# Eight Wq slices behind the x tiles, four x buffers, and six slices on Q's first 512 tokens

## The diff under test

- Wq has eight buffers instead of four. Slices 0 to 6 are each asked for when x tile 1 to 7 has landed, slice 7 right behind; a later slice when the units of the slice eight before it are done.
- x has four buffers instead of three; the fourth lies in space that SG uses later.
- Q's units: six slices on the first 512 tokens, the same six on the second, then slice by slice. The transpositions of tiles 4 to 7 come behind units 1, 2, 4 and 5, those of tiles 8 to 15 two units later than before.
- ScalarE takes a square root of a constant at its start; both Exp activations come behind tile 7. The orders of VectorE and ScalarE follow.
- The four loads of the first WK go with slices 12 to 15 instead of 8 to 11; the first WV is asked for after 24 units instead of 32.

```diff
-NXF = 3
+NXF = 4
+NWQ = 8
+NQ0 = 6
-        xf = [at(f"xf{i}", (128, D), F32, R1_O + 8192 * i) for i in range(NXF)]
+        xf = [at(f"xf{i}", (128, D), F32, R1_O + 8192 * i if i < 3 else SG_O) for i in range(NXF)]
-        WQ = [at(f"WQ{i}", (128, D), BF16, R3_O + 4096 * i) for i in range(4)]
+        WQ = [at(f"WQ{i}", (128, D), BF16, R3_O + 4096 * i) for i in range(NWQ)]
...
         def q_unit(u):
-            if u < 8:
-                return u % 4, u // 4
-            return 4 + (u - 8) // 2, u % 2
+            if u < 2 * NQ0:
+                return u % NQ0, u // NQ0
+            return u // 2, u % 2
         def q_units_to(dq):
-            return 5 + dq if dq < 4 else 2 * dq + 2
+            return NQ0 + 1 + dq if dq < NQ0 else 2 * dq + 2
...
-            load_x(1)
-            load_x(2)
-            for i in range(3, 8):
+            for i in range(1, NXF):
+                load_x(i)
+            for i in range(NXF, 8):
                 E.wait_ge(sem["xnd"], i - NXF + 1)
                 load_x(i)
...
             for i in range(8, TT):
-                E.wait_ge(sem["q_mm"], 5 + 2 * (i - 8))
+                E.wait_ge(sem["q_mm"], 6 + 2 * (i - 8))
...
-            for dq in range(4):
-                load_q(dq)
             E.memset(epsc[:, :], EPS_LN).then_inc(sem["cst"], 1)
...
-            for dq in range(4, KC):
-                E.wait_ge(sem["q_mm"], q_units_to(dq - 4))
+            for dq in range(NWQ):
+                if dq < 7:
+                    E.wait_ge(sem[f"x{(dq + 1) % NXF}_in"], 16 * ((dq + 1) // NXF + 1))
                 load_q(dq)
-                if dq == 4:
+            for dq in range(NWQ, KC):
+                E.wait_ge(sem["q_mm"], q_units_to(dq - NWQ))
+                load_q(dq)
+                if dq == NWQ:
                     E.wait_ge(sem["exp"], 2)
...
-                if 8 <= dq < 12:
-                    load_k(0, dq - 8)
-            E.wait_ge(sem["q_mm"], NU)
+                if dq >= 12:
+                    load_k(0, dq - 12)
+            E.wait_ge(sem["q_mm"], q_units_to(11))
...
-            E.wait_ge(sem["c_in"], 16)
-            E.activation(out=decf[:, :], in_=cst[:, C_POS:C_POS + TT], func=AF.Exp,
-                         scale=-1.0 / SEQ).then_inc(sem["exp"], 1)
+            E.wait_ge(sem["cst"], 1)
+            E.sqrt(out=warm[:, :], in_=epsc[:, :])
             normalise(0)
...
             trans_out(3)
-            for u in range(4):
-                normalise(4 + u)
-                q_out(u)
-                trans_out(4 + u)
+            normalise(4)
+            q_out(0)
+            normalise(5)
+            q_out(1)
+            trans_out(4)
+            normalise(6)
+            q_out(2)
+            trans_out(5)
+            q_out(3)
+            normalise(7)
+            q_out(4)
+            trans_out(6)
+            q_out(5)
+            trans_out(7)
+            E.wait_ge(sem["c_in"], 16)
+            E.activation(out=decf[:, :], in_=cst[:, C_POS:C_POS + TT], func=AF.Exp,
+                         scale=-1.0 / SEQ).then_inc(sem["exp"], 1)
...
             scales(0)
+            E.wait_ge(sem["c_in"], 16)
             E.tensor_copy(out=idb[:, :], in_=idf).then_inc(sem["idb"], 1)
...
-            stats(4)
-            scales(4)
-            for i in range(5, 8):
+            for i in range(4, 7):
                 stats(i)
                 scales(i)
-                trans_out(i - 1)
+            trans_out(4)
+            stats(7)
+            trans_out(5)
+            scales(7)
+            trans_out(6)
             trans_out(7)
...
-            for u in range(4):
+            for u in range(6):
                 q(u)
-                transposes(4 + u)
+                if u in (1, 2, 4, 5):
+                    transposes({1: 4, 2: 5, 4: 6, 5: 7}[u])
...
-            for u in range(4, NU):
+            for u in range(6, NU):
                 q(u)
-                if u >= 11 and u % 2 and u < 27:
-                    transposes(8 + (u - 11) // 2)
+                if u >= 13 and u % 2 and u < 29:
+                    transposes(8 + (u - 13) // 2)
```

More of the change, by code:

```diff
@@ L30 @@
     ["c_in", "pos_in", "bk_in", "bv_in", "wk_in", "wv_in"]
-    + [f"x{i}_in" for i in range(NXF)] + [f"wq{i}_in" for i in range(4)]
+    + [f"x{i}_in" for i in range(NXF)] + [f"wq{i}_in" for i in range(NWQ)]
     + [f"ws{i}_in" for i in range(2)] + [f"wo{i}_in" for i in range(KC)]
@@ L73, in build_program @@
         QO = at("QO", (128, KC * TOWN), BF16, QO_O)
-        xf = [at(f"xf{i}", (128, D), F32, R1_O + 8192 * i) for i in range(NXF)]
-        xn = [at(f"xn{i}", (128, D), BF16, R1_O + 8192 * NXF + 4096 * i) for i in range(2)]
+        xf = [at(f"xf{i}", (128, D), F32, R1_O + 8192 * i if i < 3 else SG_O) for i in range(NXF)]
+        xn = [at(f"xn{i}", (128, D), BF16, R1_O + 24576 + 4096 * i) for i in range(2)]
         x2T = at("x2T", (128, KC * TOWN), BF16, R1_O)
@@ L99, in build_program @@
             ("sd", (128, TT), F32, 64), ("rstd", (128, TT), F32, 64), ("nmr", (128, TT), F32, 64),
-            ("r12", (128, 8), F32, 32), ("epsc", (128, 1), F32, 32), ("ks", (128, 4), F32, 32),
+            ("r12", (128, 8), F32, 32), ("epsc", (128, 1), F32, 32), ("warm", (128, 1), F32, 32), ("ks", (128, 4), F32, 32),
             ("maxg", (128, KC + 1), F32, 96), ("s11r", (1, 130), F32, 544), ("s11c", (128, 1), F32, 32),
@@ L110, in build_program @@
         cst, idb, decf, mv, sd, rstd, nmr = (misc[k] for k in ("cst", "idb", "decf", "mv", "sd", "rstd", "nmr"))
-        r12, epsc, ks, maxg, s11r, s11c, gsc, ones = (
-            misc[k] for k in ("r12", "epsc", "ks", "maxg", "s11r", "s11c", "gsc", "ones"))
+        r12, epsc, warm, ks, maxg, s11r, s11c, gsc, ones = (
+            misc[k] for k in ("r12", "epsc", "warm", "ks", "maxg", "s11r", "s11c", "gsc", "ones"))
         idf = cst[:, C_ID:C_ID + 128]
@@ L278, in load_q @@
             def load_q(dq):
-                E.dma_start(out=WQ[dq % 4][:, :], in_=ap["wq"][dq * 128:(dq + 1) * 128, :]
-                            ).then_inc(sem[f"wq{dq % 4}_in"], 16)
+                E.dma_start(out=WQ[dq % NWQ][:, :], in_=ap["wq"][dq * 128:(dq + 1) * 128, :]
+                            ).then_inc(sem[f"wq{dq % NWQ}_in"], 16)
             def load_k(dt, j):
@@ L390, in act_prog @@
             trans_out(3)
-            for u in range(4):
-                normalise(4 + u)
-                q_out(u)
-                trans_out(4 + u)
+            normalise(4)
[15 more added lines that the diff above has]
+                         scale=-1.0 / SEQ).then_inc(sem["exp"], 1)
             E.wait_ge(sem["pos_in"], 16)
             E.activation(out=epsd[:, :], in_=epsd[:, :], func=AF.Exp, scale=1.0 / SEQ).then_inc(sem["exp"], 1)
-            for u in range(4, 10):
+            for u in range(6, 12):
                 q_out(u)
-            for s in range(5, KC):
-                if s <= 12:
-                    normalise(s + 3)
+            for s in range(6, KC):
+                if s <= 13:
+                    normalise(s + 2)
                 q_out(2 * s)
                 q_out(2 * s + 1)
-                if s <= 12:
-                    trans_out(s + 3)
+                if s <= 13:
+                    trans_out(s + 2)
             E.wait_ge(sem["r12"], 2)
@@ L693, in q @@
                 dq, tt = q_unit(u)
-                E.wait_ge(sem[f"wq{dq % 4}_in"], 16 * (dq // 4 + 1))
+                E.wait_ge(sem[f"wq{dq % NWQ}_in"], 16 * (dq // NWQ + 1))
                 bank_wait(u)
                 for kc in range(KC):
-                    m = E.matmul(out=pm[u % 4][:, :], lhsT=WQ[dq % 4][:, kc * 128:(kc + 1) * 128],
+                    m = E.matmul(out=pm[u % 4][:, :], lhsT=WQ[dq % NWQ][:, kc * 128:(kc + 1) * 128],
                                  rhs=XT[:, kc * SEQ + tt * 512:kc * SEQ + (tt + 1) * 512],
```

## The computation

```python
xn = (x - mean) / sqrt(var + 1e-5)                 # x: (4, 2048, 2048)
Q = relu(xn @ Wq.T + bq) * decay                   # 16 heads of 128, decay = exp(-pos / n)
K = relu(xn @ Wk.T + bk) * decay
V = xn @ Wv.T + bv
KV, Ksum = K^T V, K.sum(tokens)                    # for each head
s = (Q @ KV) / (Q @ Ksum + 1e-6) @ Wo.T + bo
xn2 = layernorm(xn) * ln_weight + ln_bias
g = silu(xn2 @ sign(W).T * max|W| * gamma + beta)
out = x + s * g
```

## Where the time went without the edit

| | us |
|---|---|
| time, median of 3 | 865.82 |
| profiled execution, its own time | 865.51 |
| its span, slowest core (cores 860.4 to 864.0) | 864.0 |
| TensorE matmul busy in the span | 811.1 (94%) |
| first transposition, first Q matmul | 15.43, 39.92 |

### Its profile

How to read it: one execution, slowest core, us unless ns; L and a number is a source line. 1 busy time by engine, 2 the same in 40 slices (tenths; PEclk the granted TensorE clock), 3 DMA queues, 4 the chain that set the end, 5 groups by cost and what they waited for, 6 DMA issues and landing times.

```text
span 864.0 us, 11026 instructions; the slowest of 8 cores (860.4 to 864.0 us)
## 1 busy us (share of the span) xinstructions
PE 811.1 (94%) x4034; PEld 384.9 (45%) x4115; DVE 420.3 (49%) x495; ACT 234.7 (27%) x296; POOL 38.6 (4%) x73
## 2 busy tenths in 40 slices
PE   0489999999999999999999999999998999999997
PEld 0244544454444444444444444444443444444443
DVE  3551353021591366445574537462847877444443
ACT  3482545122211121111211111211143444480000
POOL 1001100000100000000000000000010000300000
PEclk9999999999999999999999999999999999999999
DMA  8858997060330651813716436002048452999541
GB/s 207 236 99 175 236 234 136 1 97 1 53 58 1 94 154 58 173 72 87 163 67 132 112 110 110 1 7 91 2 123 202 163 195 97 172 249 232 186 162 74
DMA packets 26068, 104.13 MB, mean 121 GB/s; under 512 B 2464, under 2 KB 6688, under 8 KB 19872
## 3 DMA queue, kind: packets, MB, share of 16 engines
q0 software_dynamic: 13056, 33.56, 25.5%
q1 hardware_dynamic: 12960, 69.86, 24.4%
HBM read 128.57 MB, written 8.39 MB: 159 GB/s over the span
## 4 chain that ended last, share of the span: by engine, by line
PE 87%; DMA 4%; DVE 3%; ACT 3%; issue 2%; another core or an unknown queue 0%; DVEq 0%; ACTq 0%; SPq 0%; POOLq 0%
PE pm L762 25%; PE pm L781 25%; PE pm L872 13%; PE pm L697 9%; PE pm L793 9%; PE kvp L733 2%; DMA xf<-x 2%; ACT xn L347 1%; PE kvp L793 1%; PE pt L680 1%; DMA WQ<-wq 1%; DMA m_cst<-consts 1%; DVE m_bst L464 1%; PE pt L718 1%; DVE m_dd L492 1%
## 5 line engine op out<-in xcount | busy, mean ns | idle before, releaser
L781 PE MATMUL pm<-WV,XT 128*128 128x512 bf16 x1000 | 228.2, 379 | 1.3
L762 PE MATMUL pm<-WK,XT 128*128 128x512 bf16 x1004 | 222.4, 379 | 1.1
L762 PEld LDWEIGHTS pm<-WK,XT 128*128 128x128 bf16 x1024 | 100.0, 98 | 119.9
L781 PEld LDWEIGHTS pm<-WV,XT 128*128 128x128 bf16 x1024 | 98.3, 98 | 110.5
L697 PE MATMUL pm<-XT,WQ 128*128 128x512 bf16 x498 | 113.4, 383 | 4.5 <-DVE XT L478 3.2
L492 DVE RECIPROCAL m_dd<-m_dd 128x512 f32<-128x512 f32 x32 | 107.3, 3352 | 3.3
L414 ACT ACTIVATE KS<-m_Kt,m_decf 128x512 bf16<-128x512 f32 x64 | 46.0, 721 | 194.9 <-DVE m_Kt L587 194.9
L872 PE MATMUL pm<-QO,XT 128*128 128x512 bf16 x438 | 96.5, 379 | 0.5
L587 DVE TENSOR_TENSOR m_Kt<-pm,m_bkB 128x512 f32<-128x512 f32 x64 | 43.8, 688 | 100.4 <-PE pm L762 99.7
L421 ACT CAST m_Vx<-pm 128x512 bf16<-128x512 f32 x64 | 37.7, 589 | 189.2 <-PE pm L781 185.8
L697 PEld LDWEIGHTS pm<-XT,WQ 128*128 128x128 bf16 x512 | 49.9, 99 | 62.8 <-issue 6.8
(11 more groups left out here) (89 smaller groups left out, 479.1 us busy)
## 6 DMA issues: line engine op xcount, KB each, us to landing
xf<-x SPq DMA_DIRECT2D x16, 1024.0 KB, 11.2
WM<-ws SPq DMA_DIRECT2D x16, 1024.0 KB, 5.7
WS<-ws SPq DMA_DIRECT2D x16, 1024.0 KB, 5.0
WQ<-wq POOLq DMA_DIRECT2D x16, 512.0 KB, 16.2
WK<-wk POOLq DMA_DIRECT2D x16, 512.0 KB, 16.5
WV<-wv POOLq DMA_DIRECT2D x16, 512.0 KB, 13.0
xres<-xT SPq DMA_DIRECT2D x16, 512.0 KB, 10.2
yT<-outF SPq DMA_DIRECT2D x16, 512.0 KB, 3.3
```

The lines of the kernel that those rows point to most:

```text
L762: m = E.matmul(out=pm[u % 4][:, :], lhsT=XT[:, kc * SEQ + tc * 128:kc * SEQ + (tc + 1) * 128], rhs=WK[:, kc * 512:(kc + 1) * 512], start=( ...
L781: m = E.matmul(out=pm[u % 4][:, :], lhsT=XT[:, kc * SEQ + tc * 128:kc * SEQ + (tc + 1) * 128], rhs=WV[:, kc * 512:(kc + 1) * 512], start=( ...
```

## On the chip

New time over old: 0.9939, so faster.

The changed kernel took 860.43 us (median of 4, 860.06 to 862.06), against 866.12 us (865.42 to 866.74) of the kernel before on the same chip. The ratio is 0.9939, with a 95% interval of 0.9927 to 0.995: 5.7 us faster.

What follows compares the result with a forecast made beforehand. TensorE was taken to bound the kernel nearly throughout, except its first 40 us, so an earlier Q start moves the end. 865.8 - 7.6 (earlier start) - 1.2 (gaps behind it) = 857.0 us, range 853.0 to 861.5.

Steps and rivals of the forecast that it cites:

- the forecast range: Time of the whole changed kernel: 853.0 to 861.5 us around 857.0; faster 0.91, same 0.04, slower 0.05.
- the mechanism forecast: Before Q: Wq slices asked for behind the x tiles leave four tiles landed by roughly 20 us, so Q starts earlier.
- The forecast start: First Q matmul on TensorE: near 32.3 us instead of 39.92, from quicker tile steps and a sooner first tile.
- a first tile that comes sooner: Kernel start: with no slice beside it and no Exp table before the square root, the first tile comes some 1.8 us sooner.
- three tile steps: Between first and fourth transposition: the tile chain sets the pace, 5.0 us a step instead of 6.9, saving 5.8 us.
- the last term, the gaps behind the start: TensorE gaps after Q starts: the six-slice order gives back about 1 us, 1.2 in the sum.
- its way to slower: Q units three to six: held-back slices arrive late; three waits cost 20 us, giving 878 us; thought unlikely, slower 0.05.
- the engine time in front of the first unit: Before the first Q unit: about 29 us of DMA time holds four tiles, one slice and most of four more transfers.
- The forecast gain: Whole kernel: 865.8 us less 7.6 for the earlier Q start and 1.2 for the gaps, giving 857.0 us.

## Looking back

### Why the prediction was right, and where it was not

The time, 860.43 us, lies in the forecast range, and the mechanism forecast is the one that paid: Wq slices asked for behind the x tiles let the first four tiles land sooner, and Q starts sooner. The forecast start was 32.3 us, the measured one 32.40 instead of 39.92, a gain of 7.5 us. With the first four slices asked for at the start again, Q started at 38.4 to 39.7 us and the kernel took 863.2 us.

That the start was hit to 0.1 us is in part luck. The forecast added 1.8 us from a first tile that comes sooner and 5.8 us from three tile steps of 5.0 us instead of 6.9; measured were 1.3 us, 5.4 us, and 0.8 us between the fourth transposition and Q, for which the sum had no term. The steps, 5.1 us on average, were 5.8, 4.4 and 5.2: the chain of waits goes back to the landing of the second tile at 12.8 us, so the first step was paced by DMA and not by the tile chain. With the first Exp back at ScalarE's start the first transposition came 1.4 us later, Q 0.9 us later on the slowest core, and the kernel was not slower (859.3 us); but there the slowest cores stood for a late slice (below), which hides what an earlier start is worth. And the fourth x buffer, to which the forecast gave no term, is needed for the early start on every core. With the slices asked for behind the tiles in the kernel before, which has three x buffers, the fourth tile took 12 us to land on the slowest core, Q started at 38.4 us, and the kernel took 863.7 us. With three buffers in the changed kernel, and the broadcast loads moved so that no slice is late, Q started at 37.0 us on the slowest core instead of 32.6, and the kernel took 860.2 us instead of 855.9.

The step that failed is the last term, the gaps behind the start: about 1 us (1.2 in the sum) given back by the order that takes six Wq slices on the first 512 tokens before the second 512. It was mis-sized in both directions. The order with its buffers is worth more: with the first four slices asked for at the start, where nothing waits for a slice, the kernel was 3.7 us faster than before although Q started no sooner. But in the changed kernel this part did not give back 1 us, it lost. On the slowest core the time from the first to the last Q matmul grew from 129.2 to 131.8 us (32.4 to 164.2): the sixth slice, asked for at 39.60 us, landed 17.25 us later, TensorE stood 2.99 us for it, and the 16 matmuls behind took 6.50 us at half the clock instead of 3.62. That is 5.9 us. 131.8 - 5.9 = 125.9, 3.3 us less than before (2.2 and 2.5 us less in the two runs in which no slice was late, with the four slices at the start and with the broadcast loads moved). So the sum for the slowest cores is 7.5 + 3.3 - 5.9 = 4.9 us, the difference of their spans, 864.0 - 859.1.

The forecast had this as its way to slower, late slices at units three to six, and thought it unlikely from the engine time in front of the first unit (about 29 us). That sum left out the broadcast loads of the position row and of the two biases, which come behind the eighth x tile and now run while slices four to six are under way. They are the cause of the late slice: asked for behind the next x tile instead, the sixth slice landed 10.3 to 11.3 us after its request on the eight cores and not 13.7 to 17.2, no core waited for it, the clock stayed full there, and the kernel took 855.9 us. So the main cause of the 5.7 us is the earlier start of Q, 7.5 us, with 3.3 us from the order of units and its buffers; up to 5.9 us of both were lost again on the slowest core to a slice held up by 1 MB of broadcast loads. The forecast gain was 8.8 us, the spans fell by 4.9: the 3.9 us between are the loss of 5.9, less the 2.1 that the order gave above its term, and 0.1 at the start.

By the Trainium skill, page "DMA: Bandwidth & Descriptors", section "Queues, rings and completion order", each DMA engine takes turns among the queues that have work, a packet at a time. The trace agrees: from 45.5 to 57.0 us of the changed kernel's slowest core the software queue (the slices) and the hardware queue (the broadcast rows) moved 234 and 235 packets of the profile, though they had 76.4% and 25.2% of the engines' time. No run here shows whether a packet of the profile is a packet of that page. In this case a transfer in one queue was paid for by the other, whichever of the two TensorE waited for.

### What to carry to other kernels

When the DMA engines are full, as they were here from 45.5 to 57 us, the order of requests decides what the compute engine waits for. List every transfer that is in flight before the late one is needed, the small broadcast rows too, and move those needed much later behind it. A buffer that seems spare may be what keeps a queue from asking too late, and its worth may show only after the next wait is gone: with the broadcast loads where the change left them three x buffers took 860.7 us and four 860.4, with those loads moved 860.2 and 855.9. On several cores look at the slowest: the wait here was 0.5 us on one core and 3.0 on another, and the 3.0 set the time.

### What the runs showed of the hardware that was not expected

On the slowest core the broadcast loads cost the other queue more than their own share. The DMA queues of core 1, 45.5 to 57.0 us, in the changed kernel and then with the broadcast loads moved away (packets, MB, share of 16 engines):

```profile
q0 software_dynamic: 234, 0.83, 76.4%
q1 hardware_dynamic: 235, 0.54, 25.2%
```

```profile
q0 software_dynamic: 481, 1.74, 98.3%
q1 hardware_dynamic: 4, 0.02, 0.6%
```

The hardware queue had 25% of the engines' time, but the slices' bytes fell by half: 0.83 MB in 76.4% of 11.5 us is 10.6 us for a MB, against 6.5 without the rows. By the rows' share of the engines' time, moving them should have brought the slice 2.9 us sooner; it landed 10.7 us after its request instead of 17.25. The counts show part of the reason: beside each other the two queues moved packets one for one, 234 and 235, though the slices' packets were the larger ones. A slice packet alone took 0.38 us of an engine (98.3% of 16 engines for 11.5 us, over 481), a row packet 0.20 and a slice packet beside the rows 0.60. By an estimate from these, turns one for one at 0.38 and 0.20 us would have left some 320 slice packets; the rest of the drop to 234 is that the slices' own packets were slower beside the rows. Why they were was not tried and stays open.

The clock fell only behind some of the waits. On the slowest core of the changed kernel the granted clock (below: us; PE, PEld, DVE, ACT, POOL busy; granted clock, DMA share, GB/s) was half (1.2 of 2.4 GHz) for about six microseconds:

```profile
57.00:60.00 3.00, 2.91 (x7) 1.02 (x8) 0.00 (x0) 0.00 (x0) 0.00 (x0) 0.50 1.03 122
60.00:63.00 3.00, 3.00 (x8) 1.03 (x7) 0.00 (x0) 0.00 (x0) 0.00 (x0) 0.50 1.00 133
63.00:66.00 3.00, 1.74 (x21) 1.24 (x20) 0.69 (x1) 2.29 (x3) 0.00 (x0) 1.00 0.98 147
```

Seen over the cores, once the matmuls of Q had begun: after waits of 1.6 us or less for a slice the 16 matmuls behind took 3.61 us on every core, after waits of 1.98 to 4.30 us (five cores, in the changed kernel and in that with the first Exp at the start) they took 5.30 to 6.50, and not longer after the longer wait: 6.50 after 2.99 us, 5.30 after 4.30. On the slowest core a wait of 3 us thus cost nearly 6.
